# Neighbour means on already transformed features, with the adjacency turned by the host and read a second time in rows

### What does this kernel compute?

```python
def _L0_gnn_ref(x, adj, W_self, b_self, W_nb, b_nb, W_comb, b_comb):
    mask = (adj > 0).astype(x.dtype)
    deg = jnp.sum(mask, axis=1, keepdims=True)
    agg = mask @ x / jnp.maximum(deg, 1.0)
    self_f = x @ W_self + b_self
    nb_f = agg @ W_nb + b_nb
    out = jnp.concatenate([self_f, nb_f], axis=-1) @ W_comb + b_comb
    return jax.nn.relu(out)
...
    # third layer
    bias_mat = -1000000000.0 * (1.0 - (adj_mat > 0).astype(jnp.float32))
    coefs = jax.nn.softmax(jax.nn.leaky_relu(logits, NEG_SLOPE) + bias_mat, axis=1)
...
    x = x + _L0_gnn_ref(_layernorm(x, axis=-1), adj, ...)
    x = x + _L0_ffn_ref(_layernorm(x, axis=-1)[None], ...)[0]
    x = x + _L1_gnn_ref(_layernorm(x, axis=-1), adj, ...)
    x = x + _L1_ffn_ref(_layernorm(x, axis=-1)[None], ...)[0]
```

### What does the change do?

The host now also lays the adjacency out turned, so that a load brings 128-wide blocks that can be multiplied as they are; the two weights come turned and the two biases in columns. The normalised rows are multiplied with both weight products first, for all 16 tiles: one product is kept in float32 (`z`), the other is scaled and kept as two fp16 halves (`y16`) with a column of ones, which gives the degree. Only after all of them does the summing over neighbours begin, with two matmuls of 257 and 256 columns for each block. The adjacency is loaded a second time in rows, through two buffers, and ScalarE makes the penalty rows from it after it has done its share of the projections. The order of SyncE's loads and waits is in the diff. The penalty's sign is turned, and the third block subtracts it. Removed lines are mostly left out:

```diff
-NO_EDGE = -float(2 ** 30)
+NO_EDGE = float(2 ** 30)
...
+            adj = dram["adj_t"]
             for s in range(STAGES):
                 sp.dma_start(adj_in[:, s], adj[s]).then_inc(adj_landed[s], 16)
+            adj_rows = dram["adj"].rearrange("(t p) n -> t p n", p=P)
+            for s in range(2):
+                sp.dma_start(rows_in[:, s], adj_rows[s]).then_inc(rows_landed[s], 16)
             with sp.Fori(1, NT // STAGES) as g:
...
                 for s in range(STAGES):
...
+                    sp.wait_ge(mask_ready, g * STAGES + (s - STAGES + 1))
+                    sp.dma_start(adj_in[:, s], at2(adj, g * STAGES + s)).then_inc(adj_landed[s], 16)
+                    sp.wait_ge(edges_made, g * STAGES + (s - STAGES + 1))
+                    sp.dma_start(rows_in[:, s % 2], at2(adj_rows, g * STAGES + (s - 2))).then_inc(rows_landed[s % 2], 16)
+            for i in (NT - 2, NT - 1):
+                sp.wait_ge(edges_made, i - 1)
+                sp.dma_start(rows_in[:, i % 2], adj_rows[i]).then_inc(rows_landed[i % 2], 16)
             sp.wait_ge(zeros_ready, 2)
...
+            def normalise(t, s):
+                act.wait_ge(offset_ready, t // XCHUNK + 1)
+                if t >= 2:
+                    act.wait_ge(x_turned, t - 1)
+                nc.scalar.activation(xn[:, s], x[:, t], ACT.Identity, bias=col(offset, t), scale=col(rstd, t)
+                                     ).then_inc(xn_ready, 1)
+            def turned_out(t, s):
+                act.wait_ge(x_turned, t + 1)
+                if t >= 2:
+                    act.wait_ge(projected, t - 1)
+                nc.scalar.activation(xnT[:, s], ps_turn[s], ACT.Copy).then_inc(xnT_ready, 1)
+            def high_half(t, s):
+                act.wait_ge(projected, t + 1)
+                nc.scalar.activation(y16[:, t, 0:D], ps_nb[s], ACT.Copy).then_inc(high_ready, 1)
+            root(0)
+            normalise(0, 0)
+            normalise(1, 1)
+            act.wait_ge(w_summed, 1)
+            nc.scalar.activation(squares, ps_w[0], ACT.Square, accum_out=norm_part[:, 0:1]).then_inc(squared, 1)
+            act.wait_ge(w_summed, 2)
+            nc.scalar.activation(w_both[:, :, 0:D], ps_w[1].rearrange("p (k d) -> p k d", d=D), ACT.Copy).then_inc(w_ready, 1)
+            root(1)
+            act.wait_ge(norm_ready, 1)
+            nc.scalar.activation(norm[:, 0:1], norm[:, 0:1], ACT.Sqrt).then_inc(norm_root, 1)
+            turned_out(0, 0)
+            act.wait_ge(scale_ready, 1)
+            nc.scalar.activation(w_both[:, :, D:2 * D], ps_w[0].rearrange("p (k d) -> p k d", d=D), ACT.Copy,
+                                 scale=y_scale[:, 0:1]).then_inc(w_ready, 1)
+            root(2)
+            normalise(2, 0)
+            turned_out(1, 1)
+            normalise(3, 1)
+            root(3)
+            high_half(0, 0)
+            for t in range(2, NT):
+                turned_out(t, t % 2)
+                if t + 2 < NT:
+                    normalise(t + 2, t % 2)
+                high_half(t - 1, 1 - t % 2)
+            high_half(NT - 1, 1)
+            with act.Fori(0, NT // 2) as g:
+                for s in range(2):
+                    act.wait_ge(rows_landed[s], g * 16 + 16)
+                    nc.scalar.activation(at(edges, g * 2 + s), rows_in[:, s], ACT.Relu, bias=mem["no_edge"][:, 0:1],
+                                         scale=-NO_EDGE).then_inc(edges_made, 1)
         @block.tensor
+            for n, (wT, here, loads) in enumerate(((w_nbT, w_nb_in, 32), (w_selfT, w_self_in, 16))):
+                pe.wait_ge(here, loads)
+                for rows_ in range(KD):
+                    for m in range(KD):
+                        last = nc.tensor.matmul(ps_w[n][:, rows_ * D:(rows_ + 1) * D], wT[:, m, rows_ * P:(rows_ + 1) * P],
+                                                w_comb[:, (1 - n) * KD + m, :], start=(m == 0), stop=(m == KD - 1))
+                last.then_inc(w_summed, 1)
+            pe.wait_ge(squared, 1)
+            nc.tensor.matmul(ps_norm, ones, norm_part[:, 0:1], start=True, stop=True).then_inc(norm_summed, 1)
+            def turn(t, s):
+                pe.wait_ge(xn_ready, t + 1)
+                if t >= 2:
+                    pe.wait_ge(xnT_ready, t - 1)
+                for k in range(KD):
+                    last = nc.tensor.transpose(ps_turn[s][:, k, :], xn[:, s, k * P:(k + 1) * P], identity)
+                last.then_inc(x_turned, 1)
+            def project(t, s):
+                pe.wait_ge(xnT_ready, t + 1)
+                if t >= 2:
+                    pe.wait_ge(low_ready, t - 1)
+                    pe.wait_ge(z_ready, t - 1)
+                for k in range(KD):
+                    nc.tensor.matmul(ps_self[s], xnT[:, s, k, :], w_both[:, k, 0:D], start=(k == 0), stop=(k == KD - 1))
+                    last = nc.tensor.matmul(ps_nb[s], xnT[:, s, k, :], w_both[:, k, D:2 * D], start=(k == 0), stop=(k == KD - 1))
+                last.then_inc(projected, 1)
+            turn(0, 0)
+            turn(1, 1)
+            pe.wait_ge(b_in, 32)
             for m in range(2 * KD):
...
+                nc.tensor.matmul(ps_bias, b_cols[:, m:m + 1].to_broadcast([P, P]), w_comb[:, m, :], start=(m == 0), stop=False)
+            nc.tensor.matmul(ps_bias, ones[0:1, :], b_comb, start=False, stop=True).then_inc(bias_summed, 1)
+            pe.wait_ge(w_ready, 2)
+            for t in range(NT):
+                project(t, t % 2)
+                if t + 2 < NT:
+                    turn(t + 2, t % 2)
+            def sum_neighbours(i, s):
                 pe.wait_ge(mask_ready, i + 1)
+                if not (isinstance(i, int) and i < 2):
+                    pe.wait_ge(out_ready, i - 1)
                 for j in range(NJ):
...
+                    nc.tensor.matmul(ps_agg[s], maskT[:, s, j, :], y16[:, j, D:2 * D + 1], start=(j == 0), stop=False)
+                    last = nc.tensor.matmul(ps_agg[s][:, 0:D], maskT[:, s, j, :], y16[:, j, 0:D], start=False, stop=(j == NJ - 1))
                 last.then_inc(agg_summed, 1)
...
+            pe.wait_ge(low_ready, NT)
+            pe.wait_ge(high_ready, NT)
             sum_neighbours(0, 0)
...
+            sum_neighbours(1, 1)
+            with pe.Fori(1, NT // 2) as g:
+                for s in range(2):
+                    sum_neighbours(g * 2 + s, s)
         @block.vector
...
+            def spread(c):
+                here = chunk(c)
+                dve.wait_ge(stats_done, (c + 1) * XCHUNK)
+                layernorm_spread(nc, chain, stats[:, here], mean[:, here], var[:, here], tmp[:, here]).then_inc(var_ready, 1)
+            def invert(c):
+                here = chunk(c)
+                dve.wait_ge(sd_ready, c + 1)
+                link(nc.vector.reciprocal(rstd[:, here], var[:, here]))
+                nc.vector.scalar_tensor_tensor(out=offset[:, here], in0=mean[:, here], scalar=-1.0, in1=rstd[:, here],
+                                               op0=ALU.mult, op1=ALU.mult).then_inc(offset_ready, 1)
+            def split(t, s):
+                dve.wait_ge(projected, t + 1)
+                nc.vector.tensor_tensor(z[:, t], ps_self[s], bias, ALU.add).then_inc(z_ready, 1)
+                dve.wait_ge(high_ready, t + 1)
+                nc.vector.tensor_tensor(y16[:, t, D:2 * D], ps_nb[s], y16[:, t, 0:D], ALU.subtract).then_inc(low_ready, 1)
+            first_stats(0)
+            spread(0)
+            first_stats(1)
+            invert(0)
+            spread(1)
+            dve.wait_ge(norm_summed, 1)
+            nc.vector.tensor_scalar(norm[:, 0:1], ps_norm, 1e-30, None, ALU.max).then_inc(norm_ready, 1)
+            first_stats(2)
+            dve.wait_ge(norm_root, 1)
+            link(nc.vector.reciprocal(norm[:, 1:2], norm[:, 0:1]))
+            nc.vector.tensor_scalar(y_scale[:, 0:1], norm[:, 1:2], Y_RANGE, None, ALU.mult).then_inc(scale_ready, 1)
+            invert(1)
+            spread(2)
+            first_stats(3)
+            invert(2)
+            spread(3)
+            dve.wait_ge(bias_summed, 1)
+            nc.vector.tensor_copy(bias, ps_bias).then_inc(bias_ready, 1)
+            invert(3)
+            dve.wait_ge(bias_ready, 1)
             def make_mask(i, s, stage, landed):
                 dve.wait_ge(adj_landed[stage], landed)
...
+                nc.vector.tensor_scalar(maskT[:, s].rearrange("p j q -> p (j q)"), adj_in[:, stage], 0.0, None, ALU.is_gt
+                                        ).then_inc(mask_ready, 1)
+            def finish(i, s):
+                dve.wait_ge(agg_summed, i + 1)
+                nc.vector.tensor_scalar(rdeg[:, s, 0:1], ps_agg[s][:, D:D + 1], 1.0, y_scale[:, 0:1], ALU.max, ALU.mult
+                                        ).then_inc(rdeg_steps, 1)
                 dve.wait_ge(rdeg_steps, i * 2 + 1)
...
+                nc.vector.reciprocal(rdeg[:, s, 1:2], rdeg[:, s, 0:1]).then_inc(rdeg_steps, 1)
                 dve.wait_ge(rdeg_steps, i * 2 + 2)
...
```

(233 more changed lines are left out.)

61 lines of the change are left out of this document (5 added, 56 removed).

### What does the profiler show before the change?

How to read it: one execution, slowest core, us unless ns; L and a number is a source line. 1 busy time by engine, 2 the same in 40 slices (tenths; PEclk the granted TensorE clock), 3 DMA queues, 4 the chain that set the end, 5 groups by cost and what they waited for, 6 DMA issues and landing times. The chain is left out here.

```text
span 620.1 us, 10341 instructions
## 1 busy us (share of the span) xinstructions
PE 490.9 (79%) x2713; PEld 355.9 (57%) x2714; DVE 441.6 (71%) x940; ACT 303.4 (49%) x587; POOL 140.5 (23%) x240
## 2 busy tenths in 40 slices
PE   2699999979367999999999998101299999999333
PEld 2456667658343666666666665001288888888222
DVE  4988888743554667566666664296788999995797
ACT  2833343417612333444444443055788888886352
POOL 1300000002327550444444444491000000000021
PEclk9899999995557999999999999555689999999756
DMA  8745449208329630222223221712011111100004
GB/s 290 321 136 178 161 144 382 86 2 247 102 63 346 212 119 26 77 85 86 87 85 92 85 85 60 250 38 85 34 69 69 68 68 68 68 34 0 0 0 135
DMA packets 37109, 70.40 MB, mean 114 GB/s; under 512 B 4347, under 2 KB 29698, under 8 KB 34274
## 3 DMA queue, kind: packets, MB, share of 16 engines
q1 hardware_dynamic: 31226, 58.59, 28.1%
q0 software_dynamic: 3792, 10.39, 4.7%
q10 hardware_dynamic: 2072, 1.20, 0.6%
HBM read 40.86 MB, written 18.83 MB: 96 GB/s over the span
## 5 line engine op out<-in xcount | busy, mean ns | idle before, releaser
L917 PE MATMUL PSUM<-ARENA,SMALL 128*128 (+1 forms) x252 | 95.0, 501 | 0.0
L821 ACT ACTIVATE SMALL<-SMALL 128x192 f32<-128x192 f32 x63 | 28.7, 456 | 106.1 <-DVE SMALL L1086 106.1
L1086 DVE TENSOR_SCALAR SMALL<-PSUM,SMALL 128x192 f32<-128x192 f32 x63 | 30.1, 477 | 66.3 <-PE PSUM L918 66.3
L939 PE MATMUL PSUM<-ARENA,SMALL 97*128 (+1 forms) x252 | 72.4, 410 | 1.4 <-ACT SMALL L804 1.4
L744 POOL DMA_INDIRECT token_y<-SMALL x47 | 46.2, 982 | 97.7 <-ACT SMALL L811 97.7
L348 PE MATMUL PSUM<-ARENA 128*128 128x512 f16 x256 | 59.9, 388 | 6.1 <-DVE ARENA L468 6.1
L1324 PE MATMUL PSUM<-XLN,ARENA 128*128 128x256 f32 x256 | 61.1, 382 | 0.0
L917 PEld LDWEIGHTS PSUM<-ARENA,SMALL 128*128 128x128 f32 x252 | 44.3, 196 | 17.8 <-issue 1.5
L939 PEld LDWEIGHTS PSUM<-ARENA,SMALL 97*128 97x128 f32 x252 | 43.4, 192 | 16.1 <-issue 12.6
L1324 PEld LDWEIGHTS PSUM<-XLN,ARENA 128*128 128x128 f32 x256 | 46.5, 192 | 5.3 <-issue 0.2
L1311 PE MATMUL PSUM<-CONST,ARENA 128*128 128x128 f32 x256 | 36.9, 280 | 12.4 <-ACT ARENA L1245 12.4
(11 more groups left out here) (259 smaller groups left out, 1094.2 us busy)
## 6 DMA issues: line engine op xcount, KB each, us to landing
ARENA<-adj SPq DMA_DIRECT2D x16, 1024.0 KB, 4.8
ARENA<-EDGES SPq DMA_DIRECT2D x16, 512.0 KB, 2.9
slot_x<-ARENA SPq DMA_DIRECT2D x6, 1032.0 KB, 13.1
ARENA<-L_ffn_expert_w SPq DMA_DIRECT2D x4, 1536.0 KB, 12.6
SMALL<-slot_x SPq DMA_DIRECT2D x47, 129.0 KB, 2.1
ARENA<-token_y SPq DMA_DIRECT2D x8, 512.0 KB, 6.8
ARENA<-L_ffn_expert_w SPq DMA_DIRECT2D x4, 768.0 KB, 14.9
X<-x SPq DMA_DIRECT2D x4, 512.0 KB, 7.6
```

What stands on the lines that cost most here:

```text
L917: nc.tensor.matmul(ps_h[s], xT[:, s, k, :], of_expert(w1, e, k), start=(k == 0), stop=False)
L939: last = nc.tensor.matmul(ps_y[s], tT[0:rows_, s, k, :], of_expert(w2, e, k, rows_), start=(k == 0), stop=(k == KI - 1))
L1086: nc.vector.tensor_scalar(gate[:, s], h[:, :, 0], c(3), c(5), ALU.min, ALU.max).then_inc(S["swi"], 1)
```

### How long did it take before?

| what | value |
|---|---|
| time, median of 3 | 622.11 us (621.41 to 622.44) |
| span of the profiled execution | 620.1 us |
| first block, first instruction of the second | 138.1 us |
| busy over the span: TensorE, VectorE, ScalarE | 79%, 71%, 49% |
| DMA in the first block | 26.32 MB |
| DMA busy share from 96 to 108 us (loads and zero writes) | 0.99 to 1.02 |
| DMA busy share from 112 us to the end of the block | 0.00 to 0.01 |

### What did the forecast say?

DMA was taken to bound the first block's loop: from 55 us, 77 us of transfers plus 4 us of latencies and gaps end the block at 136 to 137 us, 1 to 2 us earlier, giving 621 us, range 614 to 628.

### What happened to the run time?

The kernel now needs 0.7% less time.

The changed kernel takes 618.27 us, median of 6 (615.74 to 619.5), and the kernel before, timed beside it, 622.28 us, median of 6. The ratio is 0.993 with a 95% interval of 0.9908 to 0.9952: faster, by about 4 us. The profiled execution has a span of 614.3 us; its time is 616.02 us, 2.3 us under the median, so its rows are read for the course of the block and for differences larger than that.

The account below looks back on a forecast made before the run.

Parts of the forecast that it names:

- TensorE was the limit, and its work shrank: First block: TensorE bounds it at about 6.5 us per tile; the change leaves about 3.6 us per tile in the loop.
- DMA becomes the limit of the loop: First block's loop: each tile loads 2.1 MB instead of 1.05 MB, so DMA sets a floor of 5 us per tile.
- the rival, that the chain of mask, sum and finish sets the pace: First block's loop, from the follow-ups: this chain sets the pace; above 610 us without 14 row loads, about 633 us with slower mask.
- Before the loop DMA idles behind a wait of SyncE: Before the first block's loop: SyncE stands at the third row tile, 7 MB are loaded, DMA idles some 25 us.
- the time ahead of the loop: First block: two projections fit before about 20 us, the other 14 take 2.2 us each, to 52 us; loop loads from 55 us.
- A second error: First block from 55 us: 26 MB of adjacency and 6.3 MB of zeros take 77 us, plus 4 us of latencies and gaps.
- The strongest way to the other side: First block: two row buffers don't keep the queue full, or projections clock lower and end 4 to 6 us later; 626 us.
- The blocks behind did the same work: Blocks after the first: they do the same work as before the change.

### Why was the prediction right, and where it was too small?

The main cause of the outcome: the first block of the changed kernel ends when DMA has moved its last byte, 4.5 us before TensorE ended it in the kernel before (second block from 133.61 us instead of 138.14 us, in an execution 2.3 us under the median), and not the 29 us earlier that the engines' work would allow (109.1 us with 14 of the 16 row loads left out). The change took the limit off TensorE and gave nearly all that this saved to DMA, as was forecast.

- **TensorE was the limit, and its work shrank.** The prediction put 6.5 us a tile before and about 3.6 us after. Without 14 of the 16 row loads TensorE was the limit of the loop again: 20.00 us busy in 20 us, and finished tiles follow each other every 3.5 us (their statistics start at 95.68 and 99.18 us). This step held.
- **DMA becomes the limit of the loop.** It was forecast from 2.1 MB a tile (1 MB turned, for the mask, and 1 MB in rows, for the penalty row) at about 425 GB/s, 5 us a tile; row tiles went out every 4.8 to 5.1 us at 427 GB/s. Nearly doubling the mask's time on VectorE changed nothing (617.03 against 618.27 us), putting the 6.3 MB of zero writes into the loop instead of behind it changed nothing (618.1 us), and taking 14.7 MB of loads away brought the kernel to 591.62 us (one execution). This step held, and the rival, that the chain of mask, sum and finish sets the pace, fell. The Trainium skill's page "DMA: Bandwidth & Descriptors" (section "Where 436 GB/s comes from") gives 435 GB/s as the ceiling of the 16 ports, and says that for transfers between device memory and SBUF one core's half of the memory's bandwidth, some 358 GB/s, binds instead. The trace agrees with the first figure and not with the second for this core running alone: 427 GB/s over 20 us of loads.
- **Before the loop DMA idles behind a wait of SyncE.** Forecast were some 25 us of idling and 7 MB loaded before, because SyncE stands at the third row tile until ScalarE makes penalty rows; measured was 8 GB/s from 28 to 50 us, and SyncE's longest wait for a penalty row was 27.1 us. That the idling costs time is shown by the zero writes put into it: 602.02 us instead of 618.27 us, with the loop starting at the same 50.7 us. The reason given was not the whole of it: without 14 of the 16 row loads, and so without that wait, SyncE stood 26.5 us for a buffer of turned tiles, and DMA moved 67 GB/s in the same stretch.
- **The term that was mis-sized is the time ahead of the loop.** The prediction let the projections (the products of the normalised tiles with the two weight products) of two tiles end near 20 us and gave the other 14 tiles TensorE's busy time of the float32 products (1.89 us) and half of a group of turns (0.61 us), 2.2 us each, to reach 52 us for the end of the projections and 55 us for the first freed row buffer. By its own terms that sum, 20 us and 14 times 2.2 us, is 50.8 us, not 52 us. The tile took 1.95 us, as the ends of consecutive groups overlap; the last projection ended at 48.2 us, and the third row load went out at 50.7 us, 4.3 us before the forecast. With the slower mask on VectorE, whose profiled execution took 617.9 us, it went out at 51.6 us.
- **A second error went the other way and hid part of the first.** From the first freed row buffer to the second block the forecast was 81 to 82 us, of which 4 us were latencies and gaps; it took 82.9 us. The 25 tiles and six writes of that stretch are 32.5 MB, 76.2 us at 427 GB/s, so some 6.7 us were lost, for instance where DMA moved 327 GB/s (50 to 60 us) and 292 GB/s (112 to 120 us). Together the block ended 3 us earlier than forecast in the profiled execution, and the kernel took 618.3 us instead of 621 us: a gain of 4 us where 1 to 2 us were expected. That the time came so near the forecast is in part luck, two errors of opposite sign.
- **The strongest way to the other side came only in small part.** It was that two row buffers don't keep the queue full or that the projections run at a lower clock. In the middle of the loop DMA's share was 1.01, and only at its two ends did it fall to 0.81 and 0.89; the granted clock in the projections was 1.00, the 2.4 GHz level.
- **The blocks behind did the same work.** From the second block's start to the third's first penalty load it was 290.1 us before and 290.3 to 290.5 us in the three runs with the zero writes moved or the mask slowed; the profiled execution of the changed kernel shows 288.7 us, which is part of why it lies 2.3 us under its median.

What stays open: the first 16 matmuls on the weights took 5.13 us in the profiled execution of the changed kernel, 6.04 us in that with the slower mask and 6.56 us in that with the zero writes in the loop, with the same code there. The third row load followed at 50.7, 51.6 and 52.3 us and the second block at 133.6, 134.5 and 135.7 us, so the difference goes through to the end; where it comes from was not tried. Nor was it tried whether more buffers, or penalty rows made earlier, would fill the idle stretch with loads.

### What carries over to other kernels?

Before a tuned loop is made cheaper on its busiest engine, add up the bytes that one turn of the loop will need: the new floor is the larger of the two, and a load that is doubled can take back nearly all of the gain. Look for stretches in which DMA idles because the engine that issues the loads stands at a wait; if the buffers are full, taking away one wait only leads to the next, but independent transfers (here zero writes that nobody needs soon) can go there, ahead of that wait, while moving them into a stretch that is already full is worth nothing. Work that is laid on an engine which waits for loads anyway can cost nothing, as the slower mask did here (14.7 us more of VectorE's time, no change in the kernel's), so don't read its busy time as a price; ask instead whether a load waits for its result.

### What did the runs show of the hardware?

- The same compare over 128x2048 int32 into bf16 takes 1.22 us alone and 2.27 us when it also accumulates a row sum. The Trainium skill's page "VectorE: DVE Perf Modes" (section "Mode 2×_2P — use both read ports for one tensor") says that a tensor_scalar out of SBUF can do two 32-bit elements a cycle. The trace fits that for the plain form, which takes 0.54 of the accumulating form's time; that the accumulating form does one element a cycle is inferred from this ratio, as no view shows VectorE's clock.
- Two matmuls of 257 and 256 columns for each block, 32 a tile, take about as long as the 16 of 512 columns did: a tile every 3.5 us when TensorE sets the pace, against 3.62 us before from the first start of a tile's products to their last end (which is longer than the step from tile to tile by the end of the last matmul, so the two figures are not quite alike).
- Six writes of about 1 MB each to device memory behind one another ran at 418 GB/s over the last 12 us, near the loads' 427 GB/s. Ahead of the loop they did not slow the projections beside them: TensorE was busy for 21.07 of 22 us with them and 21.06 without. Mixed into the loads of the loop, the stretch from 60 to 80 us came to 399 GB/s.
